# Windowed cross-attention with a quantised feed-forward: a reordering of VectorE's, GpSimd's and ScalarE's work within the slots of a pass

### Which function is being tuned?

```
def _L0_xattn_ref(x, cond, Wq, bq, Wk, bk, Wv, bv, Wo, bo):
    q = _pointwise(Wq, bq, x)
    k = _pointwise(Wk, bk, cond)
    v = _pointwise(Wv, bv, cond)
    ...
    k_win = k[:, :, idx].reshape(B, H, hd, T, W)
    v_win = v[:, :, idx].reshape(B, H, hd, T, W)
    dots = jnp.einsum('bhdt,bhdtw->bhtw', qh, k_win) * scale
    attn = jax.nn.softmax(dots, axis=-1)
    out = jnp.einsum('bhtw,bhdtw->bhdt', attn, v_win)
    return _pointwise(Wo, bo, out.reshape(B, C, T))
...
def dequantize(...):
    w = qweight[ki // pack] >> (ki % pack * bits)[:, None] & maxq
    z = qzeros[:, ni // pack] >> (ni % pack * bits)[None, :] & maxq
    return (w - z[g_idx]).astype(scales.dtype) * scales[g_idx]
...
x = x + _L0_xattn_ref(_layernorm(x, axis=-1), ctx_4096, ...)
x = x + _L0_ffn_ref(_layernorm(x, axis=-1), ...)
```

### Which lines change?

VectorE: the four multiplies of v's first half go from slots 2 and 4 to slots 3 and 4, those of the second half from slots 5 and 0 (of the next pass) to slots 7, 0 and 1; v's two turns, from slots 7 and 1, go to slot 2; the moments of x from slot 3 to slot 5; the residual and its moments behind the slot's remainder of the probabilities. The nibbles are unpacked with one instruction in place of two, and the tiles 1 to 3 in slots 0, 1 and 2 of the first pass. GpSimd: partial sums ahead of the root; the first half of the outputs in slot 2 in place of 6. ScalarE: x is normalised in slot 7 in place of slot 0 of the next pass, and in slot 7 the take-out comes ahead of the exponential. q is spread by quarters where it was by halves, so that in the first pass the first quarter goes alone, ahead of the load of x.

```
 sync, first pass:
-            spread_q(Step(0, 0), 0)
+            sp.wait_ge(q_rest, 2)
+            sp.wait_ge(q_zeroed[0], 1)
+            quarters_of_q(range(0, 1), q_first)
             load_x(Step(0, 1))
+            quarters_of_q(range(1, 2), q_spread[0])
             spread_q(Step(0, 0), 1)
...
+            def quarters_of_q(some, signal):
+                rows = slice(some[0], some[-1] + 1)
                 for h in range(H):
-                    sp.dma_start(q_diag[h:P:H, half, :, h, :],
-                                 q_parts[h:P:H, half, :, :, :].rearrange("p q a (u t) -> p (q a u) t", t=QB)
-                                 ).then_inc(q_spread[half], 16)
+                    sp.dma_start(q_diag[h:P:H, rows, :, h, :].rearrange("p f u t -> p (f u) t"),
+                                 q_parts[h:P:H, rows, :, :, :].rearrange("p f q a (u t) -> p (f q a u) t", t=QB)
+                                 ).then_inc(signal, 16)
 gpsimd, step:
+                    for st, o in lagged_octet(s, SUM_LAG, cur, done, at):
+                        half_sums(st, o)
                     if cur and s == 6 and at.k + 2 < STEPS:
                         root(at.shift(2), mean_var, x_var, rstd, shift, x_rstd)
-                    for st, o in lagged_octet(s, SUM_LAG, cur, done, at):
-                        half_sums(st, o)
                     for st, o in lagged_octet(s, NORM_LAG, cur, done, at):
                         normalise(st, o)
+                    if done2 and nxt and s == 2:
+                        outputs(at.shift(-2), 0)
                     if done2 and nxt and s == 6:
-                        outputs(at.shift(-2), 0)
                         outputs(at.shift(-2), 1)
 scalar, step:
-                    if nxt and s == (0 if done else 2):
+                    if cur and not done and s == 2:
                         norm_x(at.shift(1))
+                    if cur and s == 7 and at.k + 2 < STEPS:
+                        norm_x(at.shift(2))
...
+                    if cur and s == 7:
+                        take_out(at, 0)
                     if cur:
                         exp_bank(at, s)
                     for st, o in lagged_octet(s, TAKE_LAG, cur, done, at):
-                        take_out(st, o)
+                        if s < 7:
+                            take_out(st, o)
 vector, dequantise:
-                in_order(dequant, dve.tensor_tensor(words[c], words[c],
-                                                    shift_i[:, 0:1].broadcast_to([P, OUT_F]),
-                                                    ALU.logical_shift_right))
-                in_order(dequant, dve.tensor_scalar(words[c], words[c], 15, None, ALU.bitwise_and))
+                in_order(dequant, dve.tensor_scalar(words[c], words[c], shift_i[:, 0:1], 15,
+                                                    ALU.logical_shift_right, ALU.bitwise_and))
 vector, step:
-                    if cur and not done and s in (0, 1, 4):
-                        dequantise((1, 2, None, None, 3)[s])
+                    if cur and not done and s < KC - 1:
+                        dequantise(s + 1)
...
-                    if cur and s == (3 if done else 5) and at.k + 2 < STEPS:
+                    if cur and s == 5 and at.k + 2 < STEPS:
                         moments_x(at.shift(2))
-                    if cur and s == 5:
-                        v_diagonals(at, 1, range(0, 2))
-                    if nxt and s in (5, 6):
-                        rest_of_v(at.shift(1), s - 5)
+                    if nxt and s == 5:
+                        rest_of_v(at.shift(1), 0)
                     if done and s == 0:
-                        v_diagonals(at.shift(-1), 1, range(2, NB))
+                        v_diagonals(at.shift(-1), 1, range(1, 2))
+                        rest_of_probs(at.shift(-1), SLOTS - REST_LAG)
+                        v_diagonals(at.shift(-1), 1, range(2, 3))
                     if done and s == 1:
+                        rest_of_probs(at.shift(-1), SLOTS - REST_LAG + 1)
+                        v_diagonals(at.shift(-1), 1, range(3, NB))
+                    if done and s == 2:
+                        turn_v(at, 0)
                         turn_v(at, 1)
-                    if cur and s in (2, 4):
-                        v_diagonals(at, 0, range(s - 2, s))
+                    if cur and s in (3, 4):
+                        v_diagonals(at, 0, range(2 * s - 6, 2 * s - 4))
+                    for st, o in lagged_octet(s, SUM_LAG, cur, done, at):
+                        invert(st, o)
+                    if nxt and s == 6:
+                        rest_of_v(at.shift(1), 1)
+                    for st, q in lagged(s, REST_LAG, cur, done and s > 1, at):
+                        rest_of_probs(st, q)
+                    if cur and s == 7:
+                        v_diagonals(at, 1, range(0, 1))
                     if done and s in (6, 7):
                         residual(at.shift(-1), s - 6)
                         moments_x1(at.shift(-1), s - 6)
-                    if nxt and s == 7:
-                        turn_v(at.shift(1), 0)
-                    for st, o in lagged_octet(s, SUM_LAG, cur, done, at):
-                        invert(st, o)
-                    for st, q in lagged(s, REST_LAG, cur, done, at):
-                        rest_of_probs(st, q)
```

More of the change, by code:

```diff
@@ L126, in build @@
         k32 = sb("k32", [P, T])
-        q_parts = sb("q_parts", [P, 2, PAIRS, 2, T // 2], F16)
+        q_parts = sb("q_parts", [P, 4, PAIRS, 2, T // 4], F16)
         k_parts = sb("k_parts", [P, 2, PAIRS, T], F16)
         k_diag = [sb(f"k_diag{i}", [P, PAIRS, 2, 2, TP], F16) for i in range(2)]
-        q_diag = sb("q_diag", [P, 2, PAIRS * 2 * NU // 2, H, QB], F16)
+        q_diag = sb("q_diag", [P, 4, PAIRS * 2 * NU // 4, H, QB], F16)
         v_pairs = sb("v_pairs", [P, 2, TP, 2], F16)
@@ L214, in build @@
         spread = sem("spread")
+        q_first = sem("q_first")
         laid = sem("laid")
@@ L312, in zeros_of_q @@
         def zeros_of_q(half):
-            return q_diag[:, half, :, :, :].rearrange("p u h t -> p (u h t)").bitcast(F32)
+            return q_diag[:, 2 * half:2 * half + 2, :, :, :].rearrange("p f u h t -> p (f u h t)").bitcast(F32)
         def zeros_of_k(par):
@@ L389, in spread_q @@
                     sp.wait_ge(scored, at.shift(-1).after(8, 4 * half + 3))
+                quarters_of_q(range(2 * half, 2 * half + 2), q_spread[half])
+            def quarters_of_q(some, signal):
+                rows = slice(some[0], some[-1] + 1)
                 for h in range(H):
-                    sp.dma_start(q_diag[h:P:H, half, :, h, :],
-                                 q_parts[h:P:H, half, :, :, :].rearrange("p q a (u t) -> p (q a u) t", t=QB)
-                                 ).then_inc(q_spread[half], 16)
+                    sp.dma_start(q_diag[h:P:H, rows, :, h, :].rearrange("p f u t -> p (f u) t"),
+                                 q_parts[h:P:H, rows, :, :, :].rearrange("p f q a (u t) -> p (f q a u) t", t=QB)
+                                 ).then_inc(signal, 16)
             def step(at, done2, done, cur, nxt):
@@ L469, in rest_of_q @@
                 pool.wait_ge(q_out, at.after(2, pr))
-                pool.tensor_tensor(q_parts[:, :, pr, 1, :], q32[:, :].rearrange("p (f t) -> p f t", f=2),
+                pool.tensor_tensor(q_parts[:, :, pr, 1, :], q32[:, :].rearrange("p (f t) -> p f t", f=4),
                                    q_parts[:, :, pr, 0, :], ALU.subtract).then_inc(q_rest, 1)
@@ L603, in q_taken_out @@
                 if at.k == 0:
-                    act.activation(q_parts[:, :, pr, 0, :], q_bank(at, pr).rearrange("p (f t) -> p f t", f=2),
+                    act.activation(q_parts[:, :, pr, 0, :], q_bank(at, pr).rearrange("p (f t) -> p f t", f=4),
                                    ACT.Identity, bias=bq_sb[:, 0:1]).then_inc(q_out, 1)
@@ L612, in q_taken_out @@
                 act.activation(q32[:, :], ps_m[0][:, :], ACT.Identity, bias=bq_sb[:, 0:1])
-                act.activation(q_parts[:, :, pr, 0, :], ps_m[0][:, :].rearrange("p (f t) -> p f t", f=2), ACT.Identity,
+                act.activation(q_parts[:, :, pr, 0, :], ps_m[0][:, :].rearrange("p (f t) -> p f t", f=4), ACT.Identity,
                                bias=bq_sb[:, 0:1]).then_inc(q_out, 1)
@@ L795, in rest_of_first_q @@
                 dve.scalar_tensor_tensor(q_parts[:, :, pr, 1, :],
-                                         q_bank(Step(0, 0), pr).rearrange("p (f t) -> p f t", f=2), bq_sb[:, 0:1],
+                                         q_bank(Step(0, 0), pr).rearrange("p (f t) -> p f t", f=4), bq_sb[:, 0:1],
                                          q_parts[:, :, pr, 0, :], ALU.add, ALU.subtract).then_inc(q_rest, 1)
@@ L1074, in spread_groups @@
                 else:
-                    pe.wait_ge(dequant, 4 * c - 5)
+                    pe.wait_ge(dequant, 3 * c - 4)
```

(12 more changed lines are left out.)

### What does the profiler show before the change?

One profiled execution on the slowest core, in us unless ns is written; L12 is line 12 of the kernel. 1 busy time (PEld: TensorE's weight loads), 2 busy tenths in 40 slices (PEclk: granted clock), 3 DMA queues, 4 the chain that ended last, 5 costly groups with the idle time before them and its releaser, 6 DMA issues.

```text
span 321.9 us, 9614 instructions
## 1 busy us (share of the span) xinstructions
PE 278.7 (87%) x3869; PEld 188.1 (58%) x3869; DVE 270.4 (84%) x500; ACT 209.1 (65%) x414; POOL 188.5 (59%) x158
## 2 busy tenths in 40 slices
PE   6848876889979998999899997999899789889874
PEld 2224545766566666774676666665677367776641
DVE  5699598997899689987998789959996789799774
ACT  4621472779396966787496939695778748655842
POOL 8700867468453796469845895389556965346120
PEclk9965597999999999999999999999999999999999
DMA  4796227622763076604671276306740537000212
GB/s 135 173 144 107 65 43 119 103 68 42 119 100 75 7 91 150 154 1 57 177 114 54 40 125 104 128 14 73 166 84 2 59 93 113 3 4 0 100 69 98
DMA packets 148421, 27.13 MB, mean 84 GB/s; under 512 B 135440, under 2 KB 139668, under 8 KB 148376
## 3 DMA queue, kind: packets, MB, share of 16 engines
q1 hardware_dynamic: 147512, 25.98, 41.6%
q10 hardware_dynamic: 864, 0.53, 0.8%
HBM read 13.91 MB, written 4.19 MB: 56 GB/s over the span
## 4 chain that ended last, share of the span: by engine, by line
PE 55%; DVE 34%; issue 5%; ACT 3%; ACTq 1%; POOL 1%; POOLq 0%; DVEq 0%
PE ps_o L1177 10%; PE ps_s L1134 9%; DVE v_diag L828 9%; PE ps_m L1196 7%; PE ps_m L1209 6%; PE ps_t L1159 5%; PE ps_m L1094 4%; PE ps_m L1102 4%; DVE pt L849 3%; DVE row_max L834 3%; PE ps_s L1144 3%; DVE v_parts L817 3%; PE ps_s L1126 3%; PE ps_m L1111 2%; DVE row_sum L840 2%
## 5 line engine op out<-in xcount | busy, mean ns | idle before, releaser
L497 POOL TENSOR_TENSOR probs<-probs,inv_sum 128x1024 f32<-128x1024 f32 x32 | 61.2, 1913 | 57.3 <-DVE inv_sum L845 57.3
L642 ACT ACTIVATE probs<-ps_s 128x512 f32<-128x512 f32 x64 | 38.3, 598 | 60.0 <-PE ps_s L1144 59.5
L1177 PEld LDWEIGHTS ps_o<-pt,v_diag 128*128 128x128 f16 x1488 | 49.7, 98 | 42.4 <-issue 25.2
L1177 PE MATMUL ps_o<-pt,v_diag 128*128 128x64 f16 x1488 | 53.9, 193 | 17.6 <-DVE pt L849 10.7
L828 DVE TENSOR_SCALAR v_diag<-v_parts,batch_of_row 128x2048 f16<-128x2048 f16 x64 | 57.9, 945 | 12.5 <-PE ps_o L1177 12.5
L1134 PEld LDWEIGHTS ps_s<-k_diag,q_diag 128*128 128x128 f16 x1536 | 57.2, 101 | 10.3 <-issue 2.7
L1134 PE MATMUL ps_s<-k_diag,q_diag 128*128 128x64 f16 x1536 | 58.9, 197 | 0.0
L834 DVE TENSOR_REDUCE row_max<-ps_s 128x16 bf16<-128x512 f32 x64 | 43.4, 678 | 14.9 <-PE ps_s L1134 14.8
L661 ACT ACTIVATE att<-ps_o 32x256 f32<-32x256 f32 x124 | 46.0, 371 | 2.9 <-PE ps_o L1177 1.8
L491 POOL TENSOR_TENSOR half_sum<-probs 128x512 f32<-128x512 f32 x32 | 41.9, 1308 | 6.6 <-ACT probs L642 6.5
L849 DVE TENSOR_TENSOR pt<-ps_t,pt 128x512 f16<-128x512 f32 x62 | 40.2, 649 | 0.0
(11 more groups left out here) (134 smaller groups left out, 419.5 us busy)
## 6 DMA issues: line engine op xcount, KB each, us to landing
x_sb<-in_x SPq DMA_DIRECT2D x8, 512.0 KB, 3.9
c_sb<-in_ctx SPq DMA_DIRECT2D x8, 512.0 KB, 4.2
q_diag<-q_parts SPq DMA_DIRECT2D x128, 32.0 KB, 2.5
xr_sb<-in_x SPq DMA_DIRECT2D x8, 512.0 KB, 4.0
k_diag<-k_parts SPq DMA_DIRECT2D x28, 128.0 KB, 2.4
result<-x SPq DMA_DIRECT2D x14, 256.0 KB, 2.6
x<-in_L_ffn_qweight SPq DMA_DIRECT2D x4, 256.0 KB, 4.5
k_diag<-k_parts ACTq DMA_DIRECT2D x4, 128.0 KB, 4.2
```

The costliest lines, as they stand in the source:

```text
L497: pool.tensor_tensor(src, src, inv_sum[:, o % 2, :].unsqueeze(2).broadcast_to([P, CELLS, KB]), ALU.mult).then_inc(normed, 1)
L642: act.activation(bank_of_probs(k), ps_s[k % S_BANKS][:, :], ACT.Exp, scale=float(HD) ** -0.5).then_inc(exped, 1)
L1177: last = pe.matmul(value_banks(at, q // 2)[:, q % 2, cell:cell + 64], v_diag[:, vp, 4 * q + j, half * HH:(half + 1) * HH, :, :] .rearrange ...
```

### How long did it take before?

| what | before |
|---|---|
| median of 3 runs | 323.67 us (323.64 to 323.82) |
| the profiled execution's own time | 323.7 us |
| span in the profile | 321.9 us |
| TensorE matmul (PE) busy | 278.7 us, 87% |
| VectorE (DVE) busy | 270.4 us, 84% |
| ScalarE (ACT) busy | 209.1 us, 65% |
| GpSimd (POOL) busy | 188.5 us, 59% |
| chain that ended last: PE, DVE, issue, ACT | 55%, 34%, 5%, 3% |

### What was predicted before the run?

The prediction took TensorE alone to bound mid-pass, with VectorE holding the chain in slot 5 and between slots 7 and 0. From 323.7 us it took 10 (passes) and 3.6 (unpacking), added 0.5 lost elsewhere: about 310.5 us, range 303 to 319.

### Did it help?

The edit saved 3.0% of the run time.

The kernel after took 313.63 us (median of 4 runs, 313.3 to 314.51) against 323.65 us before (322.36 to 323.82): a ratio of 0.9703, 95% interval 0.9671 to 0.9735, or 10.0 us less. The profiled span fell from 321.9 to 312.7 us.

The account below looks back on a forecast made before the run.

Parts of the forecast that it names:

- What bounds the kernel: Steady-state pass of 34.75 us: TensorE alone from 129.61 to 147.85 us; VectorE in slot 5 and between slots 7 and 0.
- 1.7 to 2.2 us from each of five or six passes, about 10 us: VectorE's reordered pass: an estimated half of 4.23 us remains as gain, in five to six passes.
- 4.23 us of VectorE's work on the chain: Slot 5's 2.34 us, plus v's turn (1.14 us) and a multiply (0.75 us) between slots 7 and 0.
- VectorE's work per pass stays the same: VectorE in each pass: same work, nearly full, so not all of 4.23 us comes back.
- Slot 5's wait of 2.10 us for the previous pass's values: Slot 5: two multiplies of v follow this wait; VectorE holds the chain for 2.34 us, which moving them takes away.
- 3.6 us from the unpacking: Start, VectorE-bound: nibbles unpacked in three instructions instead of four, saving 4 x 0.89 = 3.6 us.
- The slower side: Slots 7 and 0: moved multiplies and ScalarE's take-out cost some 2 us a pass beyond slot 5's gain; 328 us; slower 0.10.

### Why was the prediction right, and where it was not?

The main cause of the 10.0 us is VectorE's new order within a pass, beside a GpSimd order that fits it. It took away the two waits that TensorE had in every pass: for the remainder of the probabilities, 7.9 us in five waits, and for the remainder of v, 5.3 us in six. Neither is left in the kernel after. Each comes back when its part of the order is undone. With v's turns and the residual with its moments put back in front of the remainder of the probabilities, that wait was 6.9 us again and the kernel took 327.1 us, 13.5 us more (some 3.5 us of them from a lower TensorE clock). With two of v's multiplies put back in slot 5, the wait for the remainder of v was 7.5 us in four passes and the kernel took 322.6 us, 9.0 us more. With all of VectorE's order put back it took 329.1 us. But VectorE's order alone, put into the kernel before, took 326.3 us, 2.5 us more than before. And with only GpSimd's order put back the kernel after took 321.65 us, as much as with the start's changes alone, the unpacking and q's first quarter (321.5 us).

- **What bounds the kernel: right.** The prediction said that TensorE alone holds the chain from slot 1 to slot 5, and that VectorE holds it in slot 5 and between slots 7 and 0. In a pass of the kernel after (92.24 to 125.33 us) TensorE holds the chain for 28 us without a break, and VectorE holds it once, for 4.8 us, where it held 3.2 us and 7.3 us before (147.85 to 151.03 and 157.09 to 164.35 us).
- **1.7 to 2.2 us from each of five or six passes, about 10 us: somewhat too much, and a halving without a row.** The prediction added up 4.23 us of VectorE's work on the chain and took half of it. Measured were 1.56 us a pass over five passes, 7.8 us, and 1.0 us was given back after pass 7. A row that would have bounded it is TensorE's idle time: 13.0 us in these five passes before, 2.6 us each, and 4.2 us after. The residual and its moments, 2.0 us at the head of the second stretch (157.09 to 159.13 us), were moved too and had no price in the sum.
- **The transfers of k: not seen.** The prediction had no wait for them. SyncE issues eight transfers of q behind k's first pair, and k's second pair behind these; in the shorter passes the scores' matmuls waited for it 2.71 us at the start of pass 1 and 0.83 us at pass 4. With q's transfers ahead of all of k's the kernel took 310.95 us, 2.7 us less, and each pass 33.1 us, 1.85 us less than before.
- **"VectorE's work per pass stays the same": wrong.** In passes 2 to 6 VectorE was busy 150.14 us before and 157.74 us after, 1.5 us more a pass, for the same instructions. The multiplies went from 945 to 1174 ns in the mean, because in their new slots more of them meet GpSimd's work: the eight of a pass took 7.2 us before and 8.85 us after. Before, the pairs of slots 4 and 5 ran beside GpSimd (2.08 and 2.34 us, against 1.40 us for a pair by itself); after, the pairs of slots 3 and 4 do (2.15 and 2.35 us), and two single ones in slots 0 and 1 as well (1.33 and 1.53 us, against 0.74 us). The Trainium skill says of this, in "SBUF — State Buffer", section "Who interferes with whom", that VectorE in its two-port modes and GpSimd contend for one pair of ports, and that the one that issues first holds it for the whole instruction. The traces agree: a multiply that began 0.22 us ahead of GpSimd's normalising took 0.80 us, one that began 0.12 us behind it took 2.34 us.
- **VectorE's moves taken as enough by themselves: wrong.** The sum priced only VectorE and the unpacking; as said, VectorE's order by itself lost 2.5 us. With only ScalarE's order put back the kernel took 316.5 us, 2.9 us more than after. Of GpSimd's two moves the earlier outputs are worth 0.7 us (314.37 us without them), hardly more than the spread between runs; by difference the partial sums ahead of the root are worth 7.3 us, as long as the outputs stand in slot 6. They spare VectorE a wait of 1.11 us in slot 6, so that its multiply of slot 7 begins before GpSimd's normalising (0.80 us) and not just behind it (2.34 us). With the outputs early too, as in the kernel after, the normalising has ended when the multiply begins (0.74 us).
- **Slot 5's wait of 2.10 us for the previous pass's values as the cost: only half the reason.** With two multiplies put back in slot 5 behind the moments of x, that wait came only once (1.7 us), yet 9.0 us were lost: the pair took 3.35 us beside GpSimd and held up the remainder of v, for which TensorE's output projection waited up to 1.9 us a pass.
- **3.6 us from the unpacking: mis-sized.** The start alone brought 2.3 us (321.5 us; interval 1.0 to 2.7 us), and that run holds q's first quarter too, which the prediction gave no price; the unpacking by itself was not run. The instruction costs what was assumed, 477 ns in place of 891 and 427 ns; but VectorE, now earlier, waits 1.06 us for scores in slot 1 of the first pass. The kernel after, timeline of VectorE:

```profile
27.03 0.69 DVE L849 TENSOR_REDUCE row_max<-ps_s 128x16 bf16<-128x512 f32 x1 [1.06 <-PE ps_s L1155]
27.64 0.48 DVE L920 TENSOR_SCALAR x<-x,shift_i 128x512 int32<-128x512 int32 x1
```

- **The slower side** was slots 7 and 0 stretched by the moved multiplies, to 328 us. It is what the kernel with VectorE's order alone shows in kind (326.3 us, a multiply of 2.33 us in slot 7); with GpSimd's order beside it, it did not come about.

In sum, the total of 310.5 us lay 3.1 us below the 313.6 us measured. The start was over-priced by about 1.3 us; the rest lies in the passes and the end, and 2.7 us came back when q's transfers went ahead of k's. That the sum came this close is in part luck: half of 4.23 us stood on no row, and whether the passes became shorter at all was decided by GpSimd's order, which had no price in it.

### What carries over to other kernels?

When two engines release each other in every slot, put first in each slot what the other engine waits for, and behind it what nobody needs soon: here that order on one engine was worth 15 us of 329, but only beside new orders on the others; alone it cost 2.5 us. What could be won was better told by the idle time of the engine that bounds the kernel (2.6 us a pass) than by the other engine's stretches on the chain (10.5 us). Moves on one engine can't be priced alone: look at what the other engines do in the slot that the work moves to, and at the queue that the shorter pass will reach next. The same multiply cost 0.74 us by itself, 0.80 us begun just ahead of GpSimd's instruction, and 2.33 us just behind it.

### What did the runs show of the hardware?

- A 128x2048 16-bit multiply on VectorE takes 0.74 us by itself and 2.33 to 2.34 us when GpSimd's 128x1024 normalising (1.91 us) began some 0.1 us earlier. With the start reversed the multiply took 0.80 us and the normalising 2.36 us.
- In the run with v's turns and the residual put back, TensorE was busy for 3.17 of 5.5 us and its granted clock then fell to 0.50 for some 3 us (0.61 over the next 4.3 us); after a like stretch, busy for 3.34 of 5.6 us, it stayed at 1.00. What decides between the two stays open. Passes with a fall took 36.5 and 37.0 us, those without 34.7 to 35.2 us.
- The last transfers of k took up to 4.27 us from issue to landing, where the median is 2.4 us; a 512 KB load was issued 0.1 us behind them. The same load stood as close behind those of 182.88 us, which landed in 2.4 us, so it is not the reason by itself; the reason stays open.
